# Layer 0's projections and the adjacency's conversion as jobs between the attention's units

## The chip, the cores and the metric

The kernel runs on one Trainium2 chip, on 8 cores at once. Each core computes one of 8 graphs (2048 tokens of 256 features); all share the adjacency (2048 x 2048) and the weights. The metric is the device time of the slowest core, in microseconds. One core has TensorE (PE), VectorE (DVE), ScalarE (ACT), GpSimd (POOL) and the queue of SyncE (SP), which issues most DMAs; they run their own instructions in their own order and wait for each other by semaphores.

## What is computed

Two graph layers, each followed by x = layernorm(x + layer(x)). Cut to what matters here, for layer 0:

```python
q = (x @ Wq.T + bq)   # and k, v alike; 4 heads of 64
scores = clip(einsum(q, k in 8 chunks of 256 keys) / 8, -10, 10)
scores = where(adj == 0, -10, scores)
attn = softmax(scores, axis=-1)          # inside each chunk of 256 keys
ctx = einsum(attn, v)                    # summed over the 8 chunks
out = layernorm(ctx @ Wo.T + bo + x) * gamma + beta
```

Layer 1 is a graph attention: e = leaky_relu(src_i + dst_j), masked where adj is not above 0, softmax over all keys, times the values, then elu. It needs the adjacency as bytes (`edge_bytes`) and, per query, whether it has no edge at all (`no_edge`).

## The kernel before

The program is five blocks; at the end of each all engines meet. `project_layer0`, `attend_layer0`, `finish_layer0` (output projection, both norms, layer 1's values), and `attend_layer1` follow each other; the change is in the first three.

`project_layer0` goes over 4 steps of 512 tokens. Per step PE makes two matrices of keys (two heads each) and four of queries: `wqT` holds every head's weights twice side by side, so that a head's queries come out on both halves of the partitions. ACT takes a matrix's float16 high half (L390), DVE the low half (`take_low`, L424). Queries are written straight to where the scores read them; keys are put there by four DMAs per matrix, issued on POOL's queue (`place`, L276). Values are projected in pairs of tiles, get their bias on DVE (L434), are split by ACT (L378) and POOL (L283), and kept whole for half of the key chunks (L289). The adjacency comes in 32 pieces of 128 x 1024 words through a ring of 6; for each DVE makes a clip mask (`take_edges`, L404) and the edge bytes (L407), and for every four a xor over the masks (L417). PE counts edges for the first two groups of 512 queries (L353), and `finish_layer0` for the last two (`count_edges`, L832).

`attend_layer0` goes over 128 units. A unit is 512 queries (group g), one head h, one chunk j of 256 keys; chunks are innermost, then heads, then groups. Per unit PE makes scores (L529, 4 matmuls of 512 columns) into one of two double banks `s_ps` (`S_RING` = 2); DVE masks and clips them into `probs` (L595); ACT exponentiates (L570); POOL subtracts the bfloat16 upper half, which leaves `rest` (L646); PE multiplies with the values (L553, L554, L556), where units of odd j take their first tile as float32 (L547), so that POOL needs only three quarters of the rest. DVE inverts the sums (L602), ACT scales (L579, units of j > 0), DVE adds to `tokens` (L616). The order on each engine is written out: PE makes the products of unit u and then the scores of u + 7; DVE evicts u - 4, inverts u - 2, masks u + 5; ACT scales u - 7 and exponentiates u. PE may not make the scores of u before the mask of u - 2 (`masked`):

```python
            for u in range(UNITS):
                products(u)
                if u + AHEAD + 1 < UNITS:
                    scores(u + AHEAD + 1)
```

## Time and profile before

| what | us |
|---|---|
| median of 3 runs (lowest, highest) | 538.26 (534.92, 542.24) |
| the profiled execution | 536.44 |
| its span, slowest core (all cores 525.4 to 534.7) | 534.7 |
| busy: PE, DVE, ACT, POOL | 473.7, 469.3, 395.8, 300.1 |
| first mask of layer 0's attention, from the span's start | 92.60 |
| first work of finish_layer0 | 315.49 |
| first sign of layer 1's attention | 377.83 |

The page cuts the span into 40 slices of 13.4 us; each digit is a busy share in tenths, PEclk the granted clock:

```profile
PE   4799992999999999999999979769489999999990
DVE  0499998899999999999999977992899999998885
ACT  1133331899999999999999952354899999976934
POOL 1538864899999999999999967651000000000011
PEclk9799996999999999999999989998699999999996
DMA  5999991000000000000700000000202002000004
```

The first seven slices are `project_layer0`, where the DMA digits are high; the dip in PE's line is the change of blocks; slices 8 to 23 are `attend_layer0`. An instruction's length in a timeline overlaps the next one's start by about 0.1 us, so costs are read from start to start where they follow each other. Float32 matmuls are two records each.

### The profile page before, as it was taken

The page shows a single profiled execution, that of the slowest core. Times are in us where ns is not written, and L with a number is a line of the kernel's source. Part 1 is how long each engine was busy: PE and PEld are TensorE (multiplying, and loading weights), DVE is VectorE, ACT ScalarE, POOL GpSimd, SP SyncE. Part 2 cuts the span into 40 slices and gives each one's busy share as a digit, 9 for nine tenths or more (in the row PEclk, how much of TensorE's full clock was granted, in tenths as well). Part 3 has the DMA queues.
Part 4 walks back from the last instruction along what each step waited for, and adds up shares of the span by engine and source line. Part 5 has one row for each costly group of instructions (what it writes and reads, how often), then busy time and mean ns, then how long its engine had stood idle before and what let it go on. Part 6 is the DMA issues. An engine that isn't in the chain of part 4 may idle for free. (4 is left out here: it accounts for less than half of the span.)

```text
span 534.7 us, 18756 instructions; the slowest of 8 cores (525.4 to 534.7 us)
## 1 busy us (share of the span) xinstructions
PE 473.7 (89%) x8129; PEld 372.0 (70%) x8129; DVE 469.3 (88%) x853; ACT 395.8 (74%) x760; POOL 300.1 (56%) x239
## 2 busy tenths in 40 slices
PE   4799992999999999999999979769489999999990
PEld 1455450577777777777777767548489999999990
DVE  0499998899999999999999977992899999998885
ACT  1133331899999999999999952354899999976934
POOL 1538864899999999999999967651000000000011
PEclk9799996999999999999999989998699999999996
DMA  5999991000000000000700000000202002000004
GB/s 106 288 327 294 311 284 30 1 2 3 2 2 3 1 3 3 2 1 20 217 1 3 3 1 1 0 1 1 83 2 79 9 4 82 5 4 4 6 4 157
DMA packets 19313, 31.44 MB, mean 59 GB/s; under 512 B 3296, under 2 KB 9120, under 8 KB 18848
## 3 DMA queue, kind: packets, MB, share of 16 engines
q1 hardware_dynamic: 18208, 28.15, 17.3%
q0 software_dynamic: 1024, 2.10, 1.4%
q8 instruction: 64, 1.05, 0.8%
q14 instruction: 17, 0.14, 0.1%
HBM read 26.02 MB, written 2.13 MB: 53 GB/s over the span
## 5 line engine op out<-in xcount | busy, mean ns | idle before, releaser
L646 POOL TENSOR_TENSOR attend_rest<-attend_probs 128x1024 f16<-128x1024 f32 (+1 forms) x128 | 211.0, 1680 | 13.4 <-ACT attend_probs L570 13.4
L595 DVE SCALAR_TENSOR_TENSOR attend_probs<-attend_s_ps,layer_clip_mask 128x1024 f32<-128x1024 f32 x128 | 156.6, 1225 | 13.5 <-PE attend_s_ps L529 13.5
L570 ACT ACTIVATE attend_probs<-attend_probs 128x1024 f32<-128x1024 f32 x128 | 143.9, 1124 | 13.2 <-DVE attend_probs L595 13.0
L529 PE MATMUL attend_s_ps<-staging_memory,layer_k_parts 128*128 128x512 f16 x512 | 133.1, 384 | 11.0 <-PEq L160 10.4
L1218 PE MATMUL attend_acc<-attend_high,attend_positive 128*128 128x65 bf16 x1024 | 131.8, 195 | 10.0 <-DVE attend_negative L1370 9.9
L1218 PE MATMUL attend_acc<-attend_low,attend_positive 128*128 128x65 f16 x1024 | 131.8, 195 | 0.0
L1218 PE MATMUL attend_acc<-attend_high,attend_negative 128*128 128x65 bf16 x1024 | 131.7, 194 | 0.0
L1218 PE MATMUL attend_acc<-attend_low,attend_negative 128*128 128x65 f16 x1024 | 131.7, 195 | 0.0
L1218 PEld LDWEIGHTS attend_acc<-attend_high,attend_positive 128*128 128x128 fp8e4 x1024 | 101.5, 99 | 11.0 <-issue 9.0
L579 ACT ACTIVATE attend_o_ps<-attend_o_ps,attend_inverse 128x64 f32<-128x64 f32 x448 | 105.6, 350 | 0.0
L1218 PEld LDWEIGHTS attend_acc<-attend_low,attend_negative 128*128 128x128 fp8e4 x1024 | 100.7, 98 | 0.0
L1218 PEld LDWEIGHTS attend_acc<-attend_high,attend_negative 128*128 128x128 fp8e4 x1024 | 100.4, 98 | 0.0
L1218 PEld LDWEIGHTS attend_acc<-attend_low,attend_positive 128*128 128x128 fp8e4 x1024 | 100.3, 98 | 0.0
L554 PE MATMUL attend_o_ps<-layer_v_split,attend_probs 128*128 128x64 f16 x896 | 95.5, 195 | 0.0
L553 PE MATMUL attend_o_ps<-layer_v_split,attend_probs 128*128 128x65 f16 x896 | 95.1, 192 | 0.0
L556 PE MATMUL attend_o_ps<-layer_v_split,attend_rest 128*128 128x65 f16 x896 | 94.9, 192 | 0.0
L553 PEld LDWEIGHTS attend_o_ps<-layer_v_split,attend_probs 128*128 128x128 bf16 x896 | 87.3, 101 | 7.2
L554 PEld LDWEIGHTS attend_o_ps<-layer_v_split,attend_probs 128*128 128x128 bf16 x896 | 83.2, 97 | 7.2
L1181 POOL TENSOR_TENSOR attend_var_eps<-attend_moments,const_eps 128x4 f32<-128x4 f32 x4 | 0.8, 200 | 148.4 <-DVE attend_moments L1437 148.4
L556 PEld LDWEIGHTS attend_o_ps<-layer_v_split,attend_rest 128*128 128x128 f16 x896 | 83.5, 99 | 0.0
L529 PEld LDWEIGHTS attend_s_ps<-staging_memory,layer_k_parts 128*128 128x128 f16 x512 | 41.6, 98 | 45.9 <-issue 13.1
L1241 ACT ACTIVATE attend_sign<-attend_src_row,layer_factors 128x1024 int8<-128x1024 f32 (+1 forms) x48 | 64.4, 1423 | 7.7 <-DVE attend_positive L1365 7.7
(130 smaller groups left out, 881.1 us busy)
## 6 DMA issues: line engine op xcount, KB each, us to landing
project_adj_in<-adjT SPq DMA_DIRECT2D x32, 512.0 KB, 8.4
project_xT_in<-xT SPq DMA_DIRECT2D x4, 512.0 KB, 7.5
layer_k_parts<-project_k_split POOLq DMA_DIRECT2D x32, 64.0 KB, 6.7
staging_memory<-in_x SPq DMA_DIRECT2D x4, 512.0 KB, 7.8
attend_src_row<-src_rows SPq DMA_DIRECT2D x2, 1024.0 KB, 4.8
out<-staging_memory SPq DMA_DIRECT2D x4, 512.0 KB, 3.0
layer_src_row<-src_rows SPq DMA_DIRECT2D x1, 1024.0 KB, 4.5
project_wkT<-in_Wk SPq DMA_DIRECT2D x1, 256.0 KB, 3.0
```

Source lines behind the costliest of these rows:

```text
L529: mm = nc.tensor.matmul(s_ps[u % S_RING][:, kt, :], l0.k_parts[:, h, keys], l0.q_parts[:, g, h, part], start=part == 0, stop=part == 1)
L553: nc.tensor.matmul(to[:, 0:DV], w_high, v[:, 0, :], start=first, stop=False)
L554: nc.tensor.matmul(to[:, 0:DH], w_high, v[:, 1, 0:DH], start=False, stop=False, skip_group_check=True)
L556: mm = nc.tensor.matmul(to[:, 0:DV], w_rest, v[:, 0, :], start=False, stop=last)
L570: nc.scalar.activation(probs[u % P_RING][:], probs[u % P_RING][:], ACT.Exp, bias=EXP_BIAS, scale=SCALE).then_inc(probs_ready, 1)
L579: last = nc.scalar.activation(place, place, ACT.Identity, scale=inverse[u % O_RING][:, t:t + 1])
L595: nc.vector.scalar_tensor_tensor(out=probs[u % P_RING][:], in0=s_ps[u % S_RING][:], scalar=-RAW_CLIP, in1=l0.clip_mask[:, KT * j:KT * (j + ...
L646: nc.gpsimd.tensor_tensor(rest[u % P_RING][:, :, start:], words[:, :, start:], halves[:, :, 2 * start + 1::2], ALU.subtract).then_inc(rest ...
L1181: nc.gpsimd.tensor_tensor(var_eps[p][:], moments[p][:, :, 1], c.eps[:, 0:TP], ALU.add).then_inc(variance_ready, 1)
L1218: mm = nc.tensor.matmul(to[:, side * DV:(side + 1) * DV], sides[side][:, j2, cols], part[:, side, PAIR * q + j2, :], start=start, stop=Fal ...
L1241: nc.scalar.activation(matrices(sign, u)[:, j2, :], src_row[h % 2][:, columns(n)], ACT.Sign, bias=l1.factors[:, h, MINUS_DST, j:j + 1], sc ...
```

## The change

`project_layer0` is gone, and its work is put into `attend_layer0` as jobs ahead of certain units (table `BEFORE`): K, Q and V project the keys, queries or values of one step of 512 tokens, D counts the edges of one group. A job takes one of the two double banks `s_ps`, in turn with the units' scores. K and Q are one matrix per pair of heads; queries are no longer projected twice but placed on both halves by DMA, as keys are, and the four DMAs of a job are issued on ACT's queue. Keys and queries pass through a ring of two `work` buffers with the values.

Units have their heads innermost: four units share one piece of the adjacency (256 keys by 512 queries). The clip masks of 16 pieces are kept (`CLIP_RING`); pieces 0 to 19 are converted ahead of units 0 to 19, the others ahead of every fourth unit from 21 to 65. The edge bytes are no longer made by DVE but as ACT's sign of 0.5 - adj, and an and on DVE over four pieces. The float32 products are those of odd heads, and none in the first group. The host packs the adjacency, the transposed x and the weights so that each load is contiguous per partition.

```diff
-        self.q_parts = staging.memory[:].bitcast(F16).rearrange("p (g h s q) -> p g h s q", h=H, s=2, q=QG)
...
-def project_layer0(nc, c, l0, xT, adjT, w, N):
...
-            for half in range(2):
-                for fc in range(FC):
-                    nc.gpsimd.tensor_copy(wqT[:, fc, :, half, :], wq_in[:, fc].rearrange("p (h d) -> p h d", d=DH)
-                                          ).then_inc(q_doubled, 1)
...
-def attend_layer0(nc, c, l0, context, staging, x, w, N):
+def attend_layer0(nc, c, context, staging, x, xT, adjT, w, N):
...
+    BEFORE = {0: (("K", 0), ("Q", 0), ("V", 0)), 2: (("K", 1),), 6: (("V", 1),), 10: (("K", 2),), 13: (("V", 2),),
+              17: (("K", 3),), 21: (("V", 3),), 26: (("Q", 1),), 30: (("D", 0),), 46: (("D", 1),), 56: (("Q", 2),),
+              66: (("D", 2),), 88: (("Q", 3),), 100: (("D", 3),)}
...
-            return u // NCH % H, u // (NCH * H), u % NCH
+            return u % H, u // (NCH * H), u // H % NCH
...
         def in_float32(u):
 
-            return unit(u)[2] % 2
-
+            h, g, j = unit(u)
+            return h % 2 if g > 0 else 0
+
+        def piece_before(u):
+
+            return [n for n in range(PIECES) if max(n, H * (n - CLIP_RING + 1) + 1) == u]
+
...
+            sp.dma_start(staging.wk, w["Wk"]).then_inc(k_loaded, DMA)
+            load_x(0)
+            sp.dma_start(staging.wq, w["Wq"]).then_inc(q_loaded, DMA)
+            sp.dma_start(weights_of(staging.wv), w["Wv"].rearrange("(c p) f -> p c f", p=P)).then_inc(v_loaded, DMA)
+            load_adj(0)
+            sp.dma_start(bv[:], w["bv"].partition_broadcast(P)).then_inc(bv_loaded, DMA)
+            load_x(1)
+            for n in range(1, PIECES):
+                load_adj(n)
+                if n in (2, 5):
+                    load_x(2 if n == 2 else 3)
...
+            def wait_for_bank(job):
+
+                s = slot_of[job]
+                if s < S_RING:
+                    return
+                last = slots[s - S_RING]
+                if last[0] == "D":
+                    pe.wait_ge(no_edge_ready, last[1] + 1)
+                else:
+                    pe.wait_ge(bank_read, banks_read(last))
...
             def scores(u):
+                for job in BEFORE.get(u, ()):
+                    wait_for_bank(job)
+                    if job[0] == "V":
+                        project_values(job)
+                    elif job[0] == "D":
+                        count_edges(job)
+                    else:
+                        project(job)
...
+            def take_high(job):
+                kind, st = job
+                packed = staging.wk if kind == "K" else staging.wq
+                act.wait_ge(scores_ready, slot_of[job] + 1)
+                wait_for_work(act, job)
+                for m in range(PAIRS):
+                    last = nc.scalar.activation(high_low(job)[:, m, 0, :], bank(job)[:, m, :], ACT.Identity,
+                                                bias=biases_of(packed)[:, m:m + 1])
+                last.then_inc(high_ready, 1)
...
+            def place(job):
+
+                kind, n = job
+                act.wait_ge(bank_read, banks_read(job))
...
+                            act.dma_start(to, source[:, :, half, :]).then_inc(placed[work_of[job] % W_RING], DMA)
...
+                for job in BEFORE.get(u, ()):
+                    if job[0] == "V":
+                        copy_values(job)
+                    elif job[0] == "D":
+                        find_edgeless(job)
+                    else:
+                        take_high(job)
+                    for earlier in to_place:
+                        place(earlier)
+                    to_place = [job] if job[0] in "KQ" else []
+                for n in piece_before(u):
+                    sign_edges(n)
+                for earlier in to_place:
+                    place(earlier)
+                to_place = []
...
+            def find_nonzero(n):
+
+                dve.wait_ge(adj_loaded[n % A_RING], DMA * (n // A_RING + 1))
+                if n >= CLIP_RING:
+                    dve.wait_ge(bank_read, banks_read(("U", H * (n - CLIP_RING + 1) - 1)))
+                nc.vector.tensor_scalar(clip[:, n % CLIP_RING], adj_in[n % A_RING], 0.0, EDGE_BITS, ALU.not_equal, ALU.mult
+                                        ).then_inc(nonzero_ready, 1)
+
+            def turn_to_clip(n):
+
+                words = clip[:, n % CLIP_RING].bitcast(I32)
+                dve.wait_ge(nonzero_ready, n + 1)
+                nc.vector.tensor_scalar(words, words, MINUS_CLIP_WORD, None, ALU.bitwise_xor).then_inc(mask_ready, 1)
...
             def mask(u):
+                for job in BEFORE.get(u, ()):
+                    if job[0] == "V":
+                        add_bias(job)
+                    elif job[0] != "D":
+                        take_low(job)
+                for n in piece_before(u):
+                    find_nonzero(n)
+                    turn_to_clip(n)
+                    if n % EDGE_PIECES == EDGE_PIECES - 1 and n >= EDGE_PIECES:
+                        turn_to_edges(n - EDGE_PIECES)
                 h, g, j = unit(u)
-                dve.wait_ge(scores_ready, u + 1)
...
+                if u + MASK_AHEAD == LAST_EDGES:
+                    turn_to_edges(PIECES - 1)
...
-            def count_edges(n):
-
-                for j in range(NT):
-                    mm = nc.tensor.matmul(degree[n], c.ones16[:], c.edge_bytes[:, j, late_group(n)].bitcast(F8),
-                                          start=j == 0, stop=j == NT - 1)
-                mm.then_inc(degree_ready, 1)
```

On ACT, in the attention: what stood at the change of blocks and the first units of the kernel before (L373 counts edges, L570 exponentiates, L579 scales):

```order
L378 CAST layer_v_split<-project_v_sum 128x8x64
L373 ACTIVATE const_no_edge<-project_degree,const_one_byte 128x512
L160 UNCONDITIONAL_BRANCH
L566 UNCONDITIONAL_BRANCH
L570 ACTIVATE attend_probs<-attend_probs 128x1024 x8
L579 ACTIVATE attend_o_ps<-attend_o_ps,attend_inverse 128x64 x4
L570 ACTIVATE attend_probs<-attend_probs 128x1024
```

And around job K2 (ahead of unit 10) in the changed one, where L430 takes the high halves, L421 is a piece's sign, L444 places keys, L463 exponentiates and L472 scales:

```order
L421 ACTIVATE const_edge_bytes<-staging_memory 128x2x512
L463 ACTIVATE attend_probs<-attend_probs 128x1024
L430 ACTIVATE attend_work<-attend_s_ps,staging_memory 128x512 x2
L421 ACTIVATE const_edge_bytes<-staging_memory 128x2x512
L444 DMA attend_k_parts<-attend_work 64x2x512 x4
L463 ACTIVATE attend_probs<-attend_probs 128x1024
L472 ACTIVATE attend_o_ps<-attend_o_ps,attend_inverse 128x64 x4
```

A sign, the high halves and four DMA issues have moved in ahead of an exponential.

On DVE, in the middle of the attention, the kernel before (L616 and L620 evict, L602 inverts, L595 masks):

```order
L616 TENSOR_TENSOR tokens<-attend_o_ps,tokens 128x4x64
L602 RECIPROCAL attend_inverse<-attend_o_ps 128x4
L595 SCALAR_TENSOR_TENSOR attend_probs<-attend_s_ps,layer_clip_mask 128x1024
L620 TENSOR_TENSOR tokens<-attend_o_ps,attend_inverse 128x4x64
L602 RECIPROCAL attend_inverse<-attend_o_ps 128x4
L595 SCALAR_TENSOR_TENSOR attend_probs<-attend_s_ps,layer_clip_mask 128x1024
```

And the changed one ahead of units 25 and 26, where L509 tests for non-zero, L516 is the xor, L563 masks, L583 evicts, L569 inverts and L531 takes the low halves of Q1:

```order
L509 TENSOR_SCALAR attend_clip_mask<-staging_memory 128x1024
L516 TENSOR_SCALAR attend_clip_mask<-attend_clip_mask 128x256
L563 SCALAR_TENSOR_TENSOR attend_probs<-attend_s_ps,attend_clip_mask 128x1024
L583 TENSOR_TENSOR tokens<-attend_o_ps,tokens 128x4x64
L569 RECIPROCAL attend_inverse<-attend_o_ps 128x4
L531 SCALAR_TENSOR_TENSOR attend_work<-attend_s_ps,staging_memory,attend_work 128x512 x2
L563 SCALAR_TENSOR_TENSOR attend_probs<-attend_s_ps,attend_clip_mask 128x1024
```

Between eviction and mask now stand a piece's two passes, or a job's.

On POOL, the start of the attention before (L646 makes the rest), where whole and three-quarter rests take turns:

```order
L640 UNCONDITIONAL_BRANCH
L646 TENSOR_TENSOR attend_rest<-attend_probs 128x1024
L646 TENSOR_TENSOR attend_rest<-attend_probs 128x2x384
L646 TENSOR_TENSOR attend_rest<-attend_probs 128x1024
L646 TENSOR_TENSOR attend_rest<-attend_probs 128x2x384
```

And in the changed one, with L617 and L619 the values' low half and whole copy:

```order
L617 TENSOR_TENSOR attend_v_split<-attend_work,attend_v_split 128x16x64
L619 COPY attend_v_whole<-attend_work 128x8x64
L642 TENSOR_TENSOR attend_rest<-attend_probs 128x1024 x6
L617 TENSOR_TENSOR attend_v_split<-attend_work,attend_v_split 128x16x64
L619 COPY attend_v_whole<-attend_work 128x8x64
L642 TENSOR_TENSOR attend_rest<-attend_probs 128x1024 x7
```

All rests of the first group are whole now, and the values' work stands between them.

## Rows read from the trace of the kernel before

**Rows 1.** Windows: stretch, length, busy us (instructions) by engine, clock, DMA share, GB/s.
```profile
110.00:250.00 140.00, 140.00 (x2217) 104.87 (x2216) 133.36 (x249) 138.19 (x373) 136.97 (x84) 1.00 0.01 2
...
330.00:340.00 10.00, 7.24 (x35) 4.36 (x33) 9.86 (x28) 3.12 (x7) 6.21 (x9) 1.00 0.00 0
```

**Rows 2.** Timeline (start us, length us, engine, line): DVE, layer 0's attention, both ends.
```profile
92.60 1.23 DVE L595 SCALAR_TENSOR_TENSOR attend_probs<-attend_s_ps,layer_clip_mask 128x1024 f32<-128x1024 f32 x1 [2.51 <-PE attend_s_ps L529]
...
306.42 1.23 DVE L595 SCALAR_TENSOR_TENSOR attend_probs<-attend_s_ps,layer_clip_mask 128x1024 f32<-128x1024 f32 x1
...
315.49 1.84 DVE L994 TENSOR_TENSOR finish_product<-staging_memory 128x256 f32<-128x256 f32 x2 [0.53 <-PEq L474]
```

**Rows 3.** Timeline, DVE, 189 to 193 us: three masks in a row.
```profile
189.00 1.23 DVE L595 SCALAR_TENSOR_TENSOR attend_probs<-attend_s_ps,layer_clip_mask 128x1024 f32<-128x1024 f32 x1 [0.16 <-PE attend_s_ps L529]
...
190.60 1.23 DVE L595 SCALAR_TENSOR_TENSOR attend_probs<-attend_s_ps,layer_clip_mask 128x1024 f32<-128x1024 f32 x1
...
192.41 1.23 DVE L595 SCALAR_TENSOR_TENSOR attend_probs<-attend_s_ps,layer_clip_mask 128x1024 f32<-128x1024 f32 x1 [0.16 <-PE attend_s_ps L529]
```

**Rows 4.** Timeline, ACT, 190 to 193 us: one unit.
```profile
190.33 1.10 ACT L570 ACTIVATE attend_probs<-attend_probs 128x1024 f32<-128x1024 f32 x1
191.28 0.94 ACT L579 ACTIVATE attend_o_ps<-attend_o_ps,attend_inverse 128x64 f32<-128x64 f32 x4
192.07 1.14 ACT L570 ACTIVATE attend_probs<-attend_probs 128x1024 f32<-128x1024 f32 x1
```

**Rows 5.** Timeline, PE, 190 to 194 us: two sets of scores.
```profile
191.35 1.03 PE L529 MATMUL attend_s_ps<-staging_memory,layer_k_parts 128*128 128x512 f16 x4
...
192.95 1.02 PE L529 MATMUL attend_s_ps<-staging_memory,layer_k_parts 128*128 128x512 f16 x4
```

**Rows 6.** Lines by form (busy us, mean ns): POOL, 110 to 250 us.
```profile
L646 POOL TENSOR_TENSOR attend_rest<-attend_probs 128x1024 f16<-128x1024 f32 x42 | 79.5, 1893 | 3.0 <-ACT attend_probs L570 3.0
L646 POOL TENSOR_TENSOR attend_rest<-attend_probs 128x768 f16<-128x768 f32 x42 | 61.6, 1466 | 0.0
```

**Rows 7.** Timeline, PE, the projections of layer 0.
```profile
7.30 6.69 PE L330 MATMUL project_qk_ps<-project_xT_in,project_wkT 128*128 128x512 f32 x8 [7.30 <-DMA project_xT_in<-xT]
...
45.66 3.70 PE L330 MATMUL project_qk_ps<-project_xT_in,project_wkT 128*128 128x512 f32 x8 [0.60 <-DMA project_xT_in<-xT]
...
59.51 3.62 PE L353 MATMUL project_degree<-const_edge_bytes,const_ones 128*128 128x512 fp8e4 x16
```

**Rows 8.** Lines by form, ACT, whole span.
```profile
L1241 ACT ACTIVATE attend_sign<-attend_src_row,layer_factors 128x2048 int8<-128x2048 f32 x16 | 30.5, 1996 | 0.0
...
L390 ACT ACTIVATE staging_memory<-project_qk_ps,project_bq 128x512 f16<-128x512 f32 x16 | 11.0, 686 | 19.8 <-PE project_qk_ps L330 19.8
```

**Rows 9.** Lines by form, DVE, 0 to 100 us.
```profile
L404 DVE TENSOR_SCALAR layer_clip_mask<-project_adj_in 128x1024 int8<-128x1024 int32 x32 | 26.9, 840 | 18.5 <-DMA project_adj_in<-adjT 18.5
...
L417 DVE TENSOR_SCALAR layer_clip_mask<-layer_clip_mask 128x1024 int32<-128x1024 int32 x8 | 5.5, 683 | 0.0
```

**Rows 10.** Issues: one on SP's queue (timeline), POOL's 32 (lines by form).
```profile
0.73 0.44 SPq L244 DMA_DIRECT2D project_wkT<-in_Wk  x1
...
L276 POOL DMA_DIRECT2D layer_k_parts<-project_k_split x32 | 35.6, 1122 | 13.1 <-DVE project_k_split L424 13.1
```

**Rows 11.** DMA issues by line: count, KB each, median us to landing.
```profile
layer_k_parts<-project_k_split POOLq DMA_DIRECT2D x32, 64.0 KB, 6.7
...
src_rows<-attend_rows SPq DMA_DIRECT2D x1, 32.0 KB, 1.8
```

**Rows 12.** Timeline, DVE and POOL, two places of the projection block.
```profile
32.83 1.57 POOL L283 TENSOR_TENSOR layer_v_split<-project_v_sum,layer_v_split 128x512 f16<-128x512 f32 x1
...
33.34 1.60 DVE L407 TENSOR_SCALAR const_edge_bytes<-project_adj_in 128x1024 int8<-128x1024 int32 x1
...
49.64 2.26 DVE L404 TENSOR_SCALAR layer_clip_mask<-project_adj_in 128x1024 int8<-128x1024 int32 x1
...
50.22 1.12 POOL L283 TENSOR_TENSOR layer_v_split<-project_v_sum,layer_v_split 128x512 f16<-128x512 f32 x1
```

More of the change, by code:

```diff
@@ L47 @@
 QUARTERS = 4
-LATE_COUNTS = 2
+A_RING = 5
 def allocators(nc, ctx, phase):
@@ new lines, in banks_read, with wait_for_work @@
+        def banks_read(job):
+            return sum(other[0] != "D" for other in slots[:slot_of[job] + 1])
+        def wait_for_work(engine, job):
+            i = work_of[job]
+            if i < W_RING:
+                return
+            last = worked[i - W_RING]
+            if last[0] == "V":
+                engine.wait_ge(v_split, last[1] + 1)
+                engine.wait_ge(v_whole, last[1] + 1)
+            else:
+                engine.wait_ge(placed[i % W_RING], placed_count(last))
@@ new lines, in project_values @@
+            def project_values(job):
+                kind, st = job
+                if st == 0:
+                    pe.wait_ge(v_loaded, DMA)
+                for t in range(STEP_TILES):
+                    to = bank(job)[:, t // 2, t % 2 * F:(t % 2 + 1) * F]
+                    for fc in range(FC):
+                        mm = nc.tensor.matmul(to, tokens_T(st)[:, fc, t * P:(t + 1) * P], weights_of(staging.wv)[:, fc, :],
+                                              start=fc == 0, stop=fc == FC - 1)
+                mm.then_inc(scores_ready, 1)
@@ new lines, in place @@
+            def place(job):
+                kind, n = job
+                act.wait_ge(bank_read, banks_read(job))
+                for side in range(2):
+                    source = high_low(job)[side * DH:(side + 1) * DH]
+                    for half in range(2):
+                        rows = slice(half * DH, (half + 1) * DH)
+                        if kind == "K":
+                            to = k_parts[rows, side:H:2, n * QG:(n + 1) * QG]
+                            act.dma_start(to, source[:, :, half, :]).then_inc(placed[work_of[job] % W_RING], DMA)
+                        else:
+                            to = q_parts[n % 2][rows, side:H:2, :, :]
+                            act.dma_start(to, source).then_inc(placed[work_of[job] % W_RING], DMA)
@@ new lines, in take_low @@
+            def take_low(job):
+                kind, st = job
+                packed = staging.wk if kind == "K" else staging.wq
+                dve.wait_ge(high_ready, sum(other[0] in "KQ" for other in worked[:work_of[job] + 1]))
+                for m in range(PAIRS):
+                    last = nc.vector.scalar_tensor_tensor(out=high_low(job)[:, m, 1, :], in0=bank(job)[:, m, :],
+                                                          scalar=biases_of(packed)[:, m:m + 1],
+                                                          in1=high_low(job)[:, m, 0, :], op0=ALU.add, op1=ALU.subtract)
+                last.then_inc(bank_read, 1)
@@ L604, in scaled_count @@
             def scaled_count(u):
-                return len(BY_SCALAR) * (u // NCH) + sum(j <= u % NCH for j in BY_SCALAR)
+                return sum(unit(v)[2] in BY_SCALAR for v in range(u + 1))
             def evict(u):
```

512 lines of the change are left out of this document (194 added, 318 removed).

## The prediction

> **What bounds the kernel now.** I read the windows first, then the timeline of each engine inside layer 0's attention, then the projection block ahead of it, and last the places where DVE and POOL work at once. In [rows 1] the reader is to see that the 140 us from 110 to 250 hold 140.0 us of PE, 133.4 of DVE, 138.2 of ACT and 137.0 of POOL: no engine has room there. The attention's first mask starts at 92.60, its last at 306.42, and the next block's first DVE work at 315.49 [rows 2]: 213.8 us for 128 units, and 9.1 us to drain and to change blocks.
>
> Why it is so full is in the single units. Masks start 1.60 us apart when DVE waits for nothing and 1.81 apart when it waits 0.16 for scores; the pair takes 3.41, so a unit takes 1.705 [rows 3]. PE sets it: from one set of scores to the next it needs 1.60 us in a unit without float32 products [rows 5], hence 1.81 in a unit with them. ACT needs 0.95 us for an exponential and 0.79 for the four scalings [rows 4], 1.74 in seven units of eight, 1.64 in the mean. POOL needs 1.89 us for a whole rest and 1.47 for a three-quarter one [rows 6], 1.68 in the mean. DVE needs 1.60. Four engines within 0.1 us of each other: whatever is put into this stretch lengthens it, and only the 92.60 us ahead of it can shrink.
>
> **The change, part by part.** All is measured from the first mask, since each unit needs one.
>
> *Start.* What remains ahead of the first mask is K0, Q0 and V0. x lands at 7.30 and K0's eight records take 6.69 us at the slow clock, to 14.0 [rows 7]. Q0 is as large: 6.7 us if the clock stays slow, 3.5 (the 3.70 of the later row, less the overlap of its end) if it rises, so it ends between 17.5 and 20.7. ACT then takes Q0's high half (two operations of 0.69 [rows 8]) and only then issues K0's four DMAs. An issue takes 0.44 us on SP's queue and 1.12 on POOL's [rows 10]; none on ACT is in the trace. I take 0.45, as POOL is an engine of software in its other rows too (1.89 us where ACT needs 0.95), with 0.2 and 1.12 as ends: below SP's price nothing is excluded. That gives about 23.9. V0, with as many columns in all as K0 (16 records of 256), ends on PE at 24.2, its bias (about 1.2, as a mask of the same 1024 elements) at 25.5, ACT's copy at 26.5, Q0's four issues at 28.3. Landing takes 1.8 us on a quiet queue and 6.7 on a full one [rows 11]; the first loads are some 5 MB by the code's sizes and have had 26 us by then, so I take 1.8: 30.1. The first scores run at the slow clock, 1.9 us: first mask at **32.0**, with 28 and 37 as ends. That is 60.6 us gained.
>
> *Stage A, units 0 to 19, each with a piece of the adjacency.* Per piece ACT gets a sign over 1024 elements: 1.996 us for 2048 [rows 8], so about 0.95, as for the exponential. DVE gets the nonzero test, 0.60 from start to start (its mean length of 0.84 [rows 9] has waits in it, below), and the xor on 256 words, 0.2 from 0.68 for 1024 [rows 9]: 0.80. So DVE needs 2.40, ACT 2.69, POOL, whose units are all whole in the first group now, 1.89. I take 2.8 a unit for the lock told of below (1.89 and 0.80 in turn are 2.69): 56.0. A K job takes PE 3.5 us; DVE can do 2.4 us of its own in that time, and then waits for ACT's high half (1.4) and makes the low one (1.4): 3.5 + 1.4 + 1.4 - 2.4 = 3.9, three times, 11.7. The four DMAs (1.8 on ACT) lie beside DVE's next test and mask. Behind take_low on DVE stand the mask and so ACT's next exponential. A V job: 3.5 - 2.4 + 1.2 = 2.3, twice, 4.6. Four ands on the edge bytes, 0.68 each: 2.7. **Stage A: 75.0.**
>
> *Stage B, units 20 to 65, a piece every fourth unit.* DVE 46 x 1.60 = 73.6. Twelve pieces at 0.80 and a wait of 1.3 for the lock: 25.2. V3: 3.5 + 1.2 - 1.6 = 3.1. Q1 and Q2, 3.5 + 1.4 + 1.4 - 1.6 = 4.7 each: 9.4. D0 and D1 occupy PE and one of two score banks for 3.5 us, then 0.9 of scores, less 1.6: 2.8 each, 5.6. Three ands: 2.1. **Stage B: 119.0.** ACT's own sum there is 46 x 1.64 + 12 x 0.95 + 2 x 3.2 + 2.3 = 95.5, so it is covered.
>
> *Stage C, units 66 to 127, as before.* 62 x 1.705 = 105.7, Q3 4.7, D2 and D3 5.6, the last and with one wait 2.0: **118.0.** Heads innermost changes no instruction's size; in the first group PE saves 0.21 us in 16 units, where DVE and ACT are ahead of it as bounds, so I cost it at nothing. Its cover is stage A's 2.8 us unit; without it, it would give 3.4. The doubled Q weights, half of the Q matmuls, go from PE while it has slack, in the old block. In finish_layer0 two counts go (3.5 each); DVE is busy 9.86 of 10 us there [rows 1], so I take nothing, at most 2 us.
>
> *Sum.* 32.0 + 75.0 + 119.0 + 118.0 + 9.1 = 353.1 against 315.5: 37.6 us more. The profiled execution took 536.4, so 574.0; the median shown is 538.3, 1.8 above it.
>
> **The lock.** The large term of doubt is DVE's work beside POOL's. In [rows 12] POOL's subtraction at 32.83 runs to 34.40, and DVE's test of 0.6 us issued at 33.34 ends only at 34.94. The test issued at 49.64 takes 2.26 us: it ends at 51.90, 0.56 after the second of two POOL operations, which itself was not lengthened (1.12). An equal pass that met no work of POOL's, the xor over 1024 words, takes 0.68 in the mean [rows 9]. So an integer pass of DVE waits until POOL's operation is over, and may lose to the next as well. In the projections POOL had few operations; in the attention it has one nearly always. A test at a mask's start plus 1.6 meets the rest of the unit before, with 0.9 us to go, and then the unit's own rest (1.7) is wanted: if POOL gets in between test and xor, the mask is 0.9 + 1.7 = 2.6 late, if not, under 0.9. I take 1.3, nearer the lower, since a slower unit leaves POOL idle for a third of its time.
> The Trainium skill, "SBUF — State Buffer", section "Who interferes with whom", states that copies, casts and tensor_scalar in their two-port modes share a port pair with GpSimd and that whoever starts first holds it for its whole instruction. The rows agree; by that rule alone, with POOL always next in line, the sum would be the last rival's.
>
> **Rivals.** *The lock costs little* (0.22): the test falls into POOL's gaps, as the xor of 0.2 us invites. Stage A at 2.5 a unit, B by ACT's 86.8 for units and signs and 20.2 for jobs, C without its wait: 69 + 107 + 117 = 293, 555 us; with a start at 28 and ACT's lag hiding part of the jobs, 542. For it: over the old block's 32 tests a mean of 0.84 is only 5 us of waiting in all. *Jobs hide, and it is not slower* (0.20): each stage takes only what its busiest engine is busy, ACT 56 in A and 95.5 in B, PE 105.7 + 10.5 = 116.2 in C: 267.7, which with the start is 530, or 526 with the early start. It decides from where a job's matmuls lie wholly beside masks not yet made; against it stands the ring of two score banks, which holds 1.6 us of DVE's work against a job of 3.5. *The full lock* (0.16): 2.6 at every piece, 16 us more, and 3.3 a unit in stage A, 10 more: 600. DMA issues on ACT at 1.12 would add 0.7 x 24 = 16, a part of it hidden, and lead to the same place; at 0.2 they give 6 back.
>
> **How the numbers follow.** The sum's own case, a partial lock and open bubbles, has 0.42: 574, from 560 to 590. Below 530 lies half of the second rival, above 600 half of the last, so the range is 530 to 600. About 2% is what a measurement of this kernel can tell from no change: 527.5 to 549.0. Faster: half of the hiding case, 0.10. Same: its other half and half of the cheap lock, 0.20. Slower: the rest, 0.70.
>
> **What would show it.** The first mask at 28 to 37; stage A's masks 2.7 to 2.9 us apart, stage C's 1.7; nonzero tests (the new L509) with a mean well over 0.69, up to 2 us and more in stage B, xors (L516) that take over 1 us; DVE idle 2 us or more ahead of each take_low; PE no longer busy all the time before unit 66. Tests at 0.7 everywhere would fell the lock; an attention of 270 us from first to last mask would fell the bubbles; ACT's DMA issues far from 0.45 the start and the K jobs.

## The result and the profile after

The changed kernel takes 606.21 us (median of 4 executions, 598.83 to 611.0), the kernel before 537.39 in the same session. The ratio is 1.119, 95% interval 1.114 to 1.123, some 64 us slower. I had forecast 574, with a range from 530 to 600. In two of the four executions (610.74 and 611.0) the cores of one die ran disturbed, so ratios leave such executions out, and the rows here are of another execution of the same kernel, of 600.45 us, whose dies agree.

The page of the changed kernel, its slowest core: busy time by engine, then PE, DVE and PE's granted clock in 40 slices.

```profile
PE 480.0 (80%) x8129; PEld 372.8 (62%) x8129; DVE 480.3 (80%) x841; ACT 422.4 (71%) x780; POOL 276.1 (46%) x199
...
PE   5267776597787887999979999867748999999990
...
DVE  0246989877899878799567997799469999998895
...
PEclk9775899898999898999989999889789999999996
```

The same two windows as in [rows 1], of the changed kernel.

```profile
110.00:250.00 140.00, 114.51 (x1396) 75.95 (x1395) 118.40 (x183) 104.12 (x252) 91.15 (x51) 0.91 0.20 56
330.00:340.00 10.00, 10.00 (x161) 7.46 (x158) 9.46 (x19) 8.11 (x18) 9.77 (x7) 1.00 0.01 2
```

Where [rows 1] had four engines at 133 to 140 us of 140, none is above 118.4 now: PE has 114.5, POOL 91. An attention with all its work and more spread over it has idle time on every engine, so what holds it are waits: between engines and, as shown below, inside DVE's own instructions. PE's granted clock is 0.91 where it was 1.00. In the second window, which stage C fills now, PE, DVE and POOL are busy 9.4 us or more of 10 again.

The ends of the stages on DVE, which answer to [rows 2]: the masks of units 0, 20, 66 and 127, and the next block's first work (all rows of this execution are of its slowest core, core 3).

```profile
34.51 1.22 DVE L563 SCALAR_TENSOR_TENSOR attend_probs<-attend_s_ps,attend_clip_mask 128x1024 f32<-128x1024 f32 x1 [7.94 <-PE attend_s_ps L375]
...
116.96 1.19 DVE L563 SCALAR_TENSOR_TENSOR attend_probs<-attend_s_ps,attend_clip_mask 128x1024 f32<-128x1024 f32 x1
...
248.56 1.23 DVE L563 SCALAR_TENSOR_TENSOR attend_probs<-attend_s_ps,attend_clip_mask 128x1024 f32<-128x1024 f32 x1 [0.85 <-PE attend_s_ps L375]
...
368.40 1.23 DVE L563 SCALAR_TENSOR_TENSOR attend_probs<-attend_s_ps,attend_clip_mask 128x1024 f32<-128x1024 f32 x1
...
378.94 3.58 DVE L960 TENSOR_TENSOR finish_product<-staging_memory 128x256 f32<-128x256 f32 x4 [0.55 <-PEq L172]
```

| part | forecast | measured | difference |
|---|---|---|---|
| to the first mask | 32.0 | 34.5 | +2.5 |
| stage A | 75.0 | 82.5 | +7.5 |
| stage B | 119.0 | 131.6 | +12.6 |
| stage C | 118.0 | 119.8 | +1.8 |
| drain | 9.1 | 10.5 | +1.4 |
| all behind it | 220.9 | 221.5 | +0.6 |
| sum | 574.0 | 600.4 | +26.4 |

(The last part is the execution's 600.45 less 378.94.) Stages A and B hold 20 of the 26 us.

DVE's groups from 30 to 372 us (busy us, mean ns, then idle ahead and its releasers): the pieces' xor, test and and, and the jobs' two.

```profile
L516 DVE TENSOR_SCALAR attend_clip_mask<-attend_clip_mask 128x256 int32<-128x256 int32 x31 | 31.3, 1010 | 1.1
L509 DVE TENSOR_SCALAR attend_clip_mask<-staging_memory 128x1024 int8<-128x1024 int32 x31 | 30.7, 991 | 0.0
...
L524 DVE TENSOR_SCALAR const_edge_bytes<-const_edge_bytes 128x1024 int32<-128x1024 int32 x8 | 9.9, 1242 | 0.0
L531 DVE SCALAR_TENSOR_TENSOR attend_work<-attend_s_ps,staging_memory,attend_work 128x512 f16<-128x512 f32 x12 | 8.5, 747 | 18.5 <-ACT attend_work L430 18.5
...
L541 DVE TENSOR_TENSOR attend_work<-attend_s_ps,attend_bv 128x1024 f32<-128x1024 f32 x3 | 3.7, 1225 | 10.0 <-PE attend_s_ps L344 10.0
```

The xor of 256 words has a mean of 1010 ns, longer than the test of four times as many elements. Its shortest is 0.29 us. The timeline of DVE and POOL at the piece ahead of unit 53 shows how:

```profile
208.88 1.05 DVE L509 TENSOR_SCALAR attend_clip_mask<-staging_memory 128x1024 int8<-128x1024 int32 x1
209.96 1.87 DVE L516 TENSOR_SCALAR attend_clip_mask<-attend_clip_mask 128x256 int32<-128x256 int32 x1
211.75 1.21 DVE L563 SCALAR_TENSOR_TENSOR attend_probs<-attend_s_ps,attend_clip_mask 128x1024 f32<-128x1024 f32 x1
```

```profile
207.91 1.47 POOL L642 TENSOR_TENSOR attend_rest<-attend_probs 128x768 f16<-128x768 f32 x1
209.71 1.96 POOL L642 TENSOR_TENSOR attend_rest<-attend_probs 128x1024 f16<-128x1024 f32 x1 [0.34 <-ACT attend_probs L463]
```

POOL's rest ends at 209.38, and the test, issued at 208.88, ends 0.55 later, at 209.93. POOL's next rest was asked for at 209.71, while the test still ran; it takes the gap between test and xor and runs to 211.67, and the xor ends at 211.83. The mask behind them is 2.9 us late, of which 0.94 is work. The 12 units of stage B that have a piece take 59.1 us by the starts of their masks, where the terms of the sum make 49.6 (12 x 3.7, V3's 3.1 and 2.1 for three ands). Nine of their 12 xors took 1.44 to 1.87 us. In stage A, where POOL is busy 44 of 82 us and not 85 of 132, five of 20 took 1.86 to 2.03 and one 0.58.

### The profile page after: what moved, and what is told of

It is laid out like the page before. It is cut to its first block and busy times, and to the rows that moved or that the text cites. A ratio compares the mean times of both kernels' runs of the same rounds, so it can differ in the third digit from the quotient of the medians.

```text
span 609.2 us, 18793 instructions; the slowest of 8 cores (588.3 to 609.2 us)
## 1 busy us (share of the span) xinstructions
PE 504.6 (83%) x8129; PEld 391.7 (64%) x8129; DVE 478.8 (79%) x841; ACT 422.2 (69%) x780; POOL 274.8 (45%) x199
## 5 line engine op out<-in xcount | busy, mean ns | idle before, releaser
L642 POOL TENSOR_TENSOR attend_rest<-attend_probs 128x1024 f16<-128x1024 f32 (+1 forms) x128 | 223.6, 1762 | 106.4 <-ACT attend_probs L463 106.2
L463 ACT ACTIVATE attend_probs<-attend_probs 128x1024 f32<-128x1024 f32 x128 | 147.5, 1153 | 77.2 <-DVE attend_probs L563 66.4
L375 PE MATMUL attend_s_ps<-attend_q_parts,attend_k_parts 128*128 128x512 f16 x512 | 146.1, 413 | 41.8 <-DVE attend_probs L563 18.6
L563 DVE SCALAR_TENSOR_TENSOR attend_probs<-attend_s_ps,attend_clip_mask 128x1024 f32<-128x1024 f32 x128 | 155.1, 1212 | 25.0 <-PE attend_s_ps L375 15.9
L1184 PE MATMUL attend_acc<-attend_low,attend_negative 128*128 128x65 f16 x1024 | 143.2, 201 | 1.4 <-issue 1.4
L472 ACT ACTIVATE attend_o_ps<-attend_o_ps,attend_inverse 128x64 f32<-128x64 f32 x448 | 111.8, 411 | 0.0
L402 PE MATMUL attend_o_ps<-attend_v_split,attend_probs 128*128 128x65 f16 x928 | 104.8, 199 | 5.4 <-DVE tokens L583 5.4
L402 PEld LDWEIGHTS attend_o_ps<-attend_v_split,attend_probs 128*128 128x128 bf16 x928 | 94.6, 104 | 17.0 <-DVE tokens L583 6.9
L403 PE MATMUL attend_o_ps<-attend_v_split,attend_probs 128*128 128x64 f16 x928 | 104.6, 200 | 0.0
L405 PE MATMUL attend_o_ps<-attend_v_split,attend_rest 128*128 128x65 f16 x928 | 104.1, 197 | 0.0
L375 PEld LDWEIGHTS attend_s_ps<-attend_q_parts,attend_k_parts 128*128 128x128 f16 x512 | 44.0, 102 | 88.7 <-issue 36.4
L403 PEld LDWEIGHTS attend_o_ps<-attend_v_split,attend_probs 128*128 128x128 bf16 x928 | 91.4, 101 | 10.6 <-issue 6.6
L405 PEld LDWEIGHTS attend_o_ps<-attend_v_split,attend_rest 128*128 128x128 f16 x928 | 91.2, 102 | 0.0
## 6 DMA issues: line engine op xcount, KB each, us to landing
tokens<-xT SPq DMA_DIRECT2D x3, 512.0 KB, 12.6
```

Source lines behind the costliest of these rows:

```text
L375: mm = nc.tensor.matmul(bank(("U", u))[:, kt, :], k_parts[:, h, keys], q_parts[g % 2][:, h, part], start=part == 0, stop=part == 1)
L402: nc.tensor.matmul(to[:, 0:DV], w_high, v[:, 0, :], start=first, stop=False)
L403: nc.tensor.matmul(to[:, 0:DH], w_high, v[:, 1, 0:DH], start=False, stop=False, skip_group_check=True)
L405: mm = nc.tensor.matmul(to[:, 0:DV], w_rest, v[:, 0, :], start=False, stop=last)
L463: nc.scalar.activation(probs[u % P_RING][:], probs[u % P_RING][:], ACT.Exp, bias=EXP_BIAS, scale=SCALE).then_inc(probs_ready, 1)
L472: last = nc.scalar.activation(place, place, ACT.Identity, scale=inverse[u % O_RING][:, t:t + 1])
```

## The experiments

I had three theories at the start: the lock (1), the pieces' and jobs' own work or the ring of two score banks (2), and TensorE's lower clock (3); DMA issues on ACT (A) came later. Each run is of the changed kernel with one edit unless it says otherwise. The us that stand behind a ratio are its distance from the changed kernel's 1.119, times 538 us.

### The test and the xor with two sources

```diff
-nc.vector.tensor_scalar(clip[n], adj_in[n], 0.0, EDGE_BITS, ALU.not_equal, ALU.mult)
+nc.vector.scalar_tensor_tensor(out=clip[n], in0=adj_in[n], scalar=0.0, in1=edge_bits, op0=ALU.not_equal, op1=ALU.mult)
-nc.vector.tensor_scalar(words, words, MINUS_CLIP_WORD, None, ALU.bitwise_xor)
+nc.vector.tensor_tensor(words, words, clip_words, ALU.bitwise_xor)
```

> The nonzero test and the xor of the changed kernel written with two sources (scalar_tensor_tensor with a constant, tensor_tensor with a constant word), so the same bytes come out; only the form of the two DVE instructions differs. Theory 1 (lock: DVE's one-source integer passes wait for POOL's operation): the test takes its own 1.2 us (as a mask of the same 1024 elements) and the xor 0.3, and neither waits. A piece in stage B then lengthens its unit by 1.5 us where the trace of the changed kernel has 3.4: 12 x 1.9 = 23 us less; stage A's 20 pieces gain about 0.8 each, 16 us. About 560 against the changed kernel's 600. Theory 2 (the pieces cost what DVE and ACT are busy, or the score banks' ring sets the pace): the test is 0.6 us longer in its own work, 32 x 0.6 = 19 us more, 615 to 620. Theory 3 (the low clock of TensorE in stages A and B sets the pace): no change, 600 within 6.

Measured: 632.32 us, ratio 1.177 (1.173 to 1.181), 31 us slower than the changed kernel. My escape from the lock was none. Some 16 of the 31 us are the test's own longer pass (1.19 us where it took 0.68, 31 times), which theory 2 had; the rest is waiting, as the xors, 13 us of work, took 50.0 us in all. DVE and POOL at the same piece, ahead of unit 53:

```profile
236.31 1.53 DVE L511 SCALAR_TENSOR_TENSOR attend_clip_mask<-staging_memory,const_edge_bits 128x1024 int8<-128x1024 int32 x1
237.87 2.00 DVE L519 TENSOR_TENSOR attend_clip_mask<-attend_clip_mask,const_clip_words 128x256 int32<-128x256 int32 x1
```

```profile
233.44 3.32 POOL L648 TENSOR_TENSOR attend_rest<-attend_probs 128x1024 f16<-128x1024 f32 x2 [0.29 <-ACT attend_probs L465]
237.14 2.45 POOL L648 TENSOR_TENSOR attend_rest<-attend_probs 128x1024 f16<-128x1024 f32 x1 [0.39 <-ACT attend_probs L465]
```

The xor alone takes 0.42 us (its shortest); here it takes 2.00 and ends at 239.87, just behind POOL's operation (239.59). Meanwhile the masks, which read their scores from PSUM and only the clip bytes from SBUF, keep their 1.18 to 1.23 us. So two kinds of DVE instruction wait here: one with two operands in SBUF, and one with a single operand there at the fast rate (1024 elements in 0.65 us, where a mask takes 1.2). The Trainium skill, "SBUF — State Buffer", section "Who interferes with whom", states the second part too: a DVE instruction with two SBUF inputs contends with a GpSimd one that reads SBUF. The trace agrees; I had quoted only the first part of that section.

### POOL's rest cut short

```diff
-nc.gpsimd.tensor_tensor(rest[:, :, start:], words[:, :, start:], halves[:, :, 2 * start + 1::2], ALU.subtract)
+nc.gpsimd.tensor_tensor(rest[:, :, start:start + 32], words[:, :, start:start + 32], halves[:, :, 2 * start + 1:2 * start + 65:2], ALU.subtract)
```

> POOL's subtraction is cut to 32 of its 512 columns a tile (the rest's buffers are cleared once; this leaves most of the low part of the weights out), and every DVE, ACT and PE instruction is as in the changed kernel. Theory 1 (lock): the test takes 0.65 and the xor 0.29 nearly everywhere; a piece costs its unit 1.0 us in stage B instead of 3.4 (12 x 2.4 = 29 us less), stage A falls to ACT's pace of about 2.8 a unit (20 to 26 less), the eight ands to 0.68 (4 less): about 540 to 545 against 600. Theory 2 (work or ring): POOL was not the bound, so 590 to 600. Theory 3 (clock): 590 to 600.

Measured: 570.85 us, ratio 1.061 (1.057 to 1.066), 31 us less. Not an instruction of DVE was changed, and its groups are now:

```profile
L509 DVE TENSOR_SCALAR attend_clip_mask<-staging_memory 128x1024 int8<-128x1024 int32 x31 | 22.5, 726 | 0.0
...
L516 DVE TENSOR_SCALAR attend_clip_mask<-attend_clip_mask 128x256 int32<-128x256 int32 x31 | 9.7, 312 | 1.1
...
L524 DVE TENSOR_SCALAR const_edge_bytes<-const_edge_bytes 128x1024 int32<-128x1024 int32 x8 | 5.8, 721 | 0.0
```

The xor fell from 1.01 to 0.31 us, the test from 0.99 to 0.73. DVE's three groups are 34 us shorter, the kernel 31: this is the lock's share, with what else the short rest brings. It also hands PE its rest sooner, and the granted clock from 110 to 250 us is higher than the changed kernel's 0.91:

```profile
110.00:250.00 140.00, 128.65 (x1811) 88.13 (x1809) 116.72 (x223) 122.55 (x304) 22.01 (x65) 0.99 0.16 45
```

The run does not part these from the lock; the two runs on the kernel before, below, do not need it. Theory 1 had asked for 55 to 60, so half of that is something else. Theory 2's and 3's 590 to 600 are out.

### The jobs left out, and the pieces left out

```diff
-BEFORE = {0: (("K", 0), ("Q", 0), ("V", 0)), 2: (("K", 1),), ... 100: (("D", 3),)}
+BEFORE = {0: (("K", 0), ("Q", 0), ("V", 0))}
```

> The changed kernel with the projections of tokens after the first 512 and the edge counts left out (K1 to K3, V1 to V3, Q1 to Q3, D0 to D3; scores and products read the first step's parts instead). It prices the jobs by themselves. My terms of the prediction for them add to 3 x 3.9 + 2 x 2.3 + 3.1 + 3 x 4.7 + 4 x 2.8 = 44.7 us, so 555 against 600 if they hold. If the jobs hide beside the pieces' waits (a job's matmuls run while DVE is locked out), 580 to 595. If the score banks' ring costs more than I took (two units late for each job, not one), 535 to 540.

Measured: 550.36 us, ratio 1.023 (1.020 to 1.025), 52 us less; I had 44.7. First to last mask is 285.3 us, so pieces alone put 71.5 on the 213.8 of [rows 2], where my terms for them (20 x 2.8 + 2.7 against stage A's 31.7 in the trace of before, and 27.3 in B) make 54.

```diff
-find_nonzero(n)
-turn_to_clip(n)
```

> The changed kernel with DVE's nonzero test and xor left out (the clip bytes are a constant, so every score is masked); ACT's signs, the eight ands, the transfers and all jobs stay. Theory 1 (lock): each piece gives back its full price, 3.4 us in stage B (12 x 3.4 = 41) and in stage A down to ACT's pace of 2.8 a unit (20 to 26): 535 against 600. Theory 2 (only the work of 0.95 us counts): 32 x 0.95 = 30 less, 570. Theory 3 (clock): 590 to 600.

Measured: 559.63 us, ratio 1.040 (1.038 to 1.043), 42 us less, between the two theories. DVE's two groups held 62 us, so some 20 of their time lay beside other waits: with the test gone, DVE waits 30.0 us for PE's scores (17.8 in the changed kernel). What a piece costs depends on what stands beside it: 42 us for tests and xors with the jobs there, 71.5 for whole pieces without them.

### One pass in place of two

```diff
-nc.vector.tensor_scalar(clip[n], adj_in[n], 0.0, EDGE_BITS, ALU.not_equal, ALU.mult)
-nc.vector.tensor_scalar(words, words, MINUS_CLIP_WORD, None, ALU.bitwise_xor)
+nc.vector.tensor_scalar(clip[n], adj_in[n], -0.5, 160.0, ALU.add, ALU.mult)
```

> Test and xor become one instruction of DVE, (entry - 0.5) x 160 with the output saturated to a byte: right for an adjacency of zeros and ones, which this one is. Theory 1, mended after the two-source run: any DVE instruction that takes two operands or its fast pass from SBUF waits while POOL's operation runs, and POOL's next operation starts in the gap between two such passes, so that the second pays a whole operation (1.57 us more than its own 0.29). With one pass there is no gap: a piece in stage B costs its unit 0.65 and 0 to 0.9 of waiting instead of 3.4, 12 x 2.2 = 26 us less; stage A goes toward the 71 us that the short rest gave, 10 to 12 less: about 564 against the changed kernel's 600. Theory 2 (each integer pass loses to POOL alike): half of the waits go, 12 x 1.7 + 6 = 26 less, 575. Theory 3 (only the xor's own work counts): 32 x 0.29 = 9 less, 591.

Measured: 579.22 us, ratio 1.076 (1.070 to 1.083), 23 us less. Of these, 9 are the xors' own work (31 x 0.29) and 14 their waiting: the gap is a real part. But the single test still waits (mean 1.035 us, a little more than before), so it comes near theory 2's 575 and not theory 1's 564. A piece's row, ahead of unit 53:

```profile
188.61 1.23 DVE L509 TENSOR_SCALAR attend_clip_mask<-staging_memory 128x1024 int8<-128x1024 int32 x1
```

### The transfers issued by SP

```diff
-act.dma_start(to, source[:, :, half, :]).then_inc(placed[work_of[job] % W_RING], DMA)
+sp.dma_start(to, source[:, :, half, :]).then_inc(placed[work_of[job] % W_RING], DMA)
```

> The changed kernel with the 32 transfers that place K's and Q's parts issued from SP's queue, between the adjacency's loads, not from ACT's. In the trace of the changed kernel four issues take ACT 2.5 us for K, 3.1 for Q1 and Q2 and 5.6 for Q3, in all 20 us, and ahead of the first mask another 5.7. Theory A (they stand on the path, since ACT's exponentials are behind them and DVE waits for a bank or for probabilities): 3 us of the start, half to all of the 20: 578 to 588 against 600. Theory B (they lie beside DVE's own work and the lock's waits): 597 to 603. If SP's queue holds them up behind the adjacency's transfers, scores wait for K's parts: over 605.

Measured: 587.68 us, ratio 1.094 (1.084 to 1.105), 13 us less, theory A. The rows of the changed kernel at Q3, from its matmuls to the late mask:

```profile
286.27 3.68 PE L333 MATMUL attend_s_ps<-tokens,staging_memory 128*128 128x512 f32 x8
```

```profile
291.29 1.41 DVE L531 SCALAR_TENSOR_TENSOR attend_work<-attend_s_ps,staging_memory,attend_work 128x512 f16<-128x512 f32 x2 [4.11 <-ACT attend_work L430]
...
299.38 1.19 DVE L563 SCALAR_TENSOR_TENSOR attend_probs<-attend_s_ps,attend_clip_mask 128x1024 f32<-128x1024 f32 x1
```

```profile
292.73 4.23 ACTq L447 DMA_DIRECT2D attend_q_parts<-attend_work  x4
297.00 1.06 ACT L463 ACTIVATE attend_probs<-attend_probs 128x1024 f32<-128x1024 f32 x1 [5.75 <-DVE attend_probs L563]
```

DVE waits 4.11 us for the high half, where the sum makes it 3.3 (3.5 + 1.4 - 1.6). But then four issues hold ACT for 4.23 us (7.8 and 7.3 on cores 0 and 6, where I had 1.8), and the exponential of the mask that starts at 292.62 stands behind them until 297.00; PE and the next masks follow. With the issues on SP that exponential waits 2.61 us and not 5.75:

```profile
280.82 1.06 ACT L476 ACTIVATE attend_probs<-attend_probs 128x1024 f32<-128x1024 f32 x1 [2.61 <-DVE attend_probs L569]
```

### Signs gone, then both together

```diff
-nc.scalar.activation(edge_bytes, adj_in[n], ACT.Sign, bias=0.5, scale=-1.0)
-nc.vector.tensor_scalar(words, words, 0x38383838, None, ALU.bitwise_and)
+nc.vector.tensor_scalar(words, clip_words_of_four_pieces, 0x40404040, None, ALU.bitwise_and)
```

> As b1_one_pass, and ACT's 32 signs (1.04 us each, 33 in all) are gone: the edge bytes are made by the same eight ands of DVE from the clip bytes (as 2.0, and DVE's signs of layer 1 as 64, so that the layer's ratios stay). If ACT is the next bound of stage A once the lock's part is gone (0.95 + 0.79 + 1.04 = 2.8 a unit), 8 to 12 us less than b1_one_pass: about 554. If DVE's pass with its wait stays the bound, no less than b1_one_pass within 4 us: 564.

Measured: 578.93 us, ratio 1.077 (1.067 to 1.087), the same as with one pass. 32 signs of 1.08 us are gone from ACT, and nothing follows: ACT was no bound.

> b3_clip_edges with the transfers issued from SP's queue. By theory A another 12 to 20 us less than b3_clip_edges: 535 to 545, level with the kernel before (538). By theory B, as b3_clip_edges. What is left over the kernel before is then the jobs' 13 turns in the ring of two score banks (50 us by a3_no_jobs) less the 60 us of the front.

Measured: 569.5 us (two executions, no ratio), 9 less than without SP's issues; I had hoped for 12 to 20.

### The K and V jobs ahead of the attention

```diff
-0: (K0, Q0, V0), 2: (K1), 6: (V1), 10: (K2), 13: (V2), 17: (K3), 21: (V3)
+0: (K0, Q0, V0, K1, V1, K2, V2, K3, V3), and the first 8 pieces' tests between them
```

> From b4_all: K1 to K3 and V1 to V3 run ahead of the first mask, with the tests of the first 8 pieces between them; the other tests stand at every second unit. A job costs PE's 3.7 us there, not the 4 to 6 of a turn in the ring, and POOL has nothing to lock with. First mask at 28.7 + 6 x 4.2 + 2 = 56; stage A 20 x 1.6 + 7 tests at 1.7 = 44 to 50, where b4_all has 73; the rest as b4_all. Theory 1 (turns in the ring are what a job costs): 2 to 5 us more in front than saved, or less, 562 to 572 against b4_all's 569. Theory 2 (the jobs' bubbles and the lock's waits add up in stage A, so that less of them lets both go): stage A at 40, 555. If it were below 538 it would beat the kernel before; I do not expect it.

Measured: 563.06 us (one execution, no ratio). On core 0 the first mask is at 47.6 us against 28.7 in the kernel it starts from: six jobs and seven more tests cost 18.9 us in front. Stage A takes 48.3 against 73.0, 24.7 less, and stage B 1.4 more, though it gave up V3: it got two tests of stage A. So the front is cheaper than the inside by some 4 us. It is the best version of the change and still 27 us slower than the kernel before.

### The same pair put into the kernel before

```diff
+if u in range(65, 126, 4):
+    nc.vector.tensor_scalar(spare_clip, spare_in, 0.0, EDGE_BITS, ALU.not_equal, ALU.mult)
+    nc.vector.tensor_scalar(spare_words, spare_words, MINUS_CLIP_WORD, None, ALU.bitwise_xor)
 dve.wait_ge(scores_ready, u + 1)
```

> The kernel before, untouched but for 16 spare pairs of test and xor on DVE, ahead of every fourth mask from unit 65 on, with nothing that reads them: the price of a pair in a stretch where four engines are full. Theory 1 (the test waits for POOL's operation, POOL's next one starts in the gap, and the xor waits for that whole): 3.4 us each, 54 in all, 591 against 538; test 0.65 and up to 1.9 more, xor 1.9. Theory 3 (their own 0.95 only): 15, 553. If the pair is hidden in the waits for scores (0.16 us in a unit): 538 to 548.

> As c2_pairs_before without the xors: 16 spare tests only. Theory 1: 0.65 and a wait of 0.9 for the operation in progress, 1.55 each, 25 in all, 562; the xor's part is then the difference to c2_pairs_before, 29 us, 1.8 each, a whole operation of POOL. Own work only: 10, 548.

Measured: with pairs 580.74 us, ratio 1.083 (1.078 to 1.087); with tests alone 555.49, ratio 1.036 (1.033 to 1.039). So 44 us, 2.8 a pair, and 19 us, 1.2 a test; the xor, 0.29 us of work, costs 1.6 in the mean. Rows of both kernels, first the pair, then the test, DVE ahead of POOL each time:

```profile
276.76 1.84 DVE L597 TENSOR_SCALAR attend_spare_clip<-layer_clip_mask 128x1024 int8<-128x1024 int32 x1
278.63 1.86 DVE L601 TENSOR_SCALAR attend_spare_clip<-attend_spare_clip 128x256 int32<-128x256 int32 x1
280.53 1.23 DVE L606 SCALAR_TENSOR_TENSOR attend_probs<-attend_s_ps,layer_clip_mask 128x1024 f32<-128x1024 f32 x1
```

```profile
274.73 5.62 POOL L657 TENSOR_TENSOR attend_rest<-attend_probs 128x1024 f16<-128x1024 f32 x3 [0.29 <-ACT attend_probs L574]
```

```profile
255.88 1.87 DVE L597 TENSOR_SCALAR attend_spare_clip<-layer_clip_mask 128x1024 int8<-128x1024 int32 x1
```

```profile
253.88 3.32 POOL L654 TENSOR_TENSOR attend_rest<-attend_probs 128x1024 f16<-128x1024 f32 x2 [0.30 <-ACT attend_probs L574]
257.41 2.08 POOL L654 TENSOR_TENSOR attend_rest<-attend_probs 128x1024 f16<-128x1024 f32 x1 [0.22 <-ACT attend_probs L574]
```

POOL's three operations run from 274.73 to 280.35; the test ends at 278.60 and the xor at 280.49, each just behind one of them. Nine of the sixteen pairs look like this one; in the others the work met POOL idle and took 0.7 and 0.3. The spare tests took 1.67 to 1.87 us each (the one shown ends at 257.75, behind POOL's operation that ends at 257.20). That is under the 54 and 25 us that I expected, since the three units behind a late mask run at DVE's 1.5 to 1.6 and make up some 0.5 us.

Only the run with tests leaves the clock out. The granted clock of these stretches, with pairs and then with tests, and scores of the first at the lower of the two levels (they take 1.02 us at the upper):

```profile
200.00:350.00 150.00, 125.25 (x1722) 91.31 (x1720) 138.87 (x222) 107.53 (x285) 108.32 (x64) 0.87 0.08 22
```

```profile
200.00:325.00 125.00, 108.45 (x1682) 80.08 (x1680) 124.45 (x201) 104.95 (x281) 107.97 (x63) 1.00 0.09 27
```

```profile
215.13 1.89 PE L533 MATMUL attend_s_ps<-staging_memory,layer_k_parts 128*128 128x512 f16 x4 [2.97 <-DVE attend_probs L606]
```

So the 2.8 us are a mean of two cases. Four units with a pair that meets POOL twice take 9.95 us, 3.1 over the kernel before (4 x 1.705). Where a mask came 1.1 to 1.9 us late, as its scores ran wholly or in part at the lower clock, POOL was late too, and the next pair met it idle and made its own mask only 1.0 late. That happened seven times. The price of the locked xor alone is therefore 1.9 (3.1 - 1.2), a whole operation of POOL, and the 1.6 holds some of the clock.

## Why the prediction was wrong in size and right in kind

**The start (right).** Forecast 32.0 for the first mask, with ends at 28 and 37; 34.5 on the core shown, 32.7 to 35.2 over all. The issues on ACT were mis-sized inside it (0.45 taken, 0.8 measured: Q0's four took 3.22), and the wait for Q0's parts ends it, as said.

**Stage A (mis-sized, +7.5).** "I take 2.8 a unit for the lock told of below." The 14 units with a piece and no job take 3.3 in the mean, 46.5 us with their ands, where the sum has 41.9. Six take 2.05 to 2.46, DVE's own work, three up to 3.23, and five take 4.35 to 5.76, where the xor or the and waited for POOL. V's were the other miss: 2.8 + 2.3 = 5.1 forecast, 7.8 and 7.1 measured. V1's because its 16 matmuls ran at the lower clock, 6.44 us where V2's took 3.72; V2's because its test and xor took 3.6. The K jobs' sum held: 7.3, 5.7 and 6.6 for 6.7. The sign named for them, DVE idle 2 us or more ahead of each low half, was there for K1 and four others, and missed at K2 (1.86).

```profile
41.57 1.41 DVE L531 SCALAR_TENSOR_TENSOR attend_work<-attend_s_ps,staging_memory,attend_work 128x512 f16<-128x512 f32 x2 [3.78 <-ACT attend_work L430]
```

**Stage B (the step that failed, +12.6).** "I take 1.3, nearer the lower, since a slower unit leaves POOL idle for a third of its time." The choice between 0.9 and 2.6 was made on POOL's mean idle share. But a share of idle time is the wrong measure: in the rows above POOL's next operation is asked for while the test runs, and takes the gap behind it; all it needs is that one is asked for within the test's time. Test and xor take 2.60 us together in the mean of these 12, 1.0 of work and 1.6 of waiting, where I had 0.8 and 1.3 (6.0 us in all). The three ands take 3.7 us for 2.1, two of 0.68 and one of 2.38. What is left, V3's unit above all, is 5.0 for 3.1: V3's matmuls ran at the lower clock, 6.66 us for 3.72. With 9.5 us this is most of the stage's miss. Over both stages DVE's three groups hold 71.9 us, some 36 of them waiting if each is held against its shortest length, and the short rest gave back 31, where the sum had 24 (12 x 1.3 and 20 x 0.4): the lock's term was 7 to 12 us short. The way it went is the last rival's, POOL getting in between test and xor, in nine of 12 pieces, and a stage A unit of 3.3; its price, 2.6 of waiting, was too high for most of the nine (1.7 to 2.8). That its time of 600 us was met is in part luck, since V's matmuls at the lower clock and the long issues on ACT filled the rest. It had the lowest chance of the four. The rows that could have told are in [rows 12], where the one pass that met two POOL operations lost to both.

**Stage C and the jobs.** 118.0 forecast, 119.8 measured, and that it is so near is luck. From the mask ahead of Q3's low half to unit 99's, 12 units take 31.8 us, where the sum had 25.2; the stage's other parts took 4.7 less than the sum. With the issues on SP the same 12 units take 25.3 (core 0). The jobs as a whole were forecast at 44.7 us and cost 52. The four issues behind Q3 held ACT 4.23 us where I had 1.8. Why an issue is longer there is not shown: four took 2.53 for K1 and K2 and 3.25 to 3.84 for K3, Q1 and Q2, with the DMA engines busy 0.40 (K2) to 0.64 (K3 and Q3) of the time. On SP's queue all issues together gave back 13 us.

**Signs on ACT (right, and nothing to gain).** I had ACT's sum covered by the others' in stage B, and the run without signs is no faster. **finish_layer0 at nothing (right):** 219.7 us from its first DVE work to the span's end, against 219.2 before.

**The rivals.** The cheap lock is out by the short rest's 31 us, hiding jobs by their 52. Theory 3, the clock, was not tried by itself. From 110 to 250 us the granted clock was 0.91, where [rows 1] has 1.00. PE stood idle ahead of V1, and its 16 matmuls then ran at the lower level:

```profile
52.26 6.44 PE L344 MATMUL attend_s_ps<-staging_memory,tokens 128*128 128x256 f32 x16 [3.21 <-DVE attend_probs L563]
```

Against V2's 3.72, V1 and V3 lost 5.7 us to it together, and DVE waited for both. That is a part of what the jobs cost; how much of the rest is the clock's stays open. From first to last mask the attention grew by 120 us, of which leaving out the jobs gives back 52 and leaving out tests and xors 42. The other 26 hold the ands, which no run leaves out, and what pieces and jobs cost each other. Whether a kernel with both left out would come to the old 213.8 is open too.

## What to carry to other kernels

Before work is moved into a stretch where GpSimd is busy, look which of its DVE instructions have two operands in SBUF, or one at the fast rate, and price each at the length of GpSimd's operation, not its own: a 0.29 us xor cost 1.6 in the mean, 1.9 where it met one. Two such passes in a row pay twice, as GpSimd's next operation enters the gap; one fused pass gave 23 us back, 9 of them its own work. The chance of such a wait is read from what is asked for while the first pass runs, not from a mean idle share. And a block that looks slow in front may be cheap because less competes there: for the 58 us that vanished from the front, 120 came up inside.

## What the runs showed of the hardware

- A DVE instruction with two SBUF operands waits for GpSimd's running operation as the fast one-operand pass does: an xor of 256 words took 0.42 us alone and 2.00 beside a rest; masks with one operand in PSUM never took over 1.23.
- A GpSimd operation asked for while a waiting DVE pass still ran went ahead of the next such pass: asked for at 209.71, test ended 209.93, xor ended 211.83, behind it.
- Four DMA issues on ACT took from 2.53 us (K1, K2) to 4.23 (Q3; 7.8 on another core), and ACT computed nothing meanwhile.
- With 16 pairs put into a full stretch the granted clock fell from 1.00 to 0.87, and scores issued after PE had been idle 2.97 us took 1.89 us for 1.02; with 16 single tests it stayed at 1.00.
